# A graph-attention layer on one core: a hand-fetched tile in every super, and the one-hot written in fp32 by VectorE behind the merge

**Profiler page.** One profiled execution on the slowest core, in us unless ns is written; L12 is line 12 of the kernel. 1 busy time (PEld: TensorE's weight loads), 2 busy tenths in 40 slices (PEclk: granted clock), 3 DMA queues, 4 the chain that ended last, 5 costly groups with the idle time before them and its releaser, 6 DMA issues.

```text
span 3090.6 us, 46636 instructions
## 1 busy us (share of the span) xinstructions
PE 1475.3 (48%) x8371; PEld 1230.6 (40%) x8372; DVE 1577.2 (51%) x4485; ACT 776.9 (25%) x2304; POOL 1535.7 (50%) x1635
## 2 busy tenths in 40 slices
PE   2524555455454364363553533544544544444555
PEld 2423444344343353352442433433534434433444
DVE  2545555554454553553644545545545545545557
ACT  1432222222122221221221222212222222222223
POOL 6414555554554464554563654544644544545520
PEclk6755665655555555555555665655555555565656
DMA  4542222222222222221222222222222222222221
GB/s 142 177 137 71 75 63 77 77 62 68 77 68 61 74 72 59 77 69 56 80 70 67 72 65 72 69 61 77 70 61 77 67 61 78 64 60 79 68 64 36
DMA packets 131275, 230.42 MB, mean 75 GB/s; under 512 B 45539, under 2 KB 90231, under 8 KB 124215
## 3 DMA queue, kind: packets, MB, share of 16 engines
q0 software_dynamic: 51968, 109.76, 14.0%
q1 hardware_dynamic: 44075, 87.75, 8.6%
q10 hardware_dynamic: 34932, 30.38, 3.0%
HBM read 182.03 MB, written 45.71 MB: 74 GB/s over the span
## 4 chain that ended last, share of the span: by engine, by line
SPq 51%; issue 37%; DVE 3%; another core or an unknown queue 2%; PE 2%; DMA 1%; ACT 1%; ACTq 1%; DVEq 0%
SPq L340 41%; SPq L95 6%; DVE bank_rn L874 1%; DMA flag_mem<-resets 1%; SPq L465 1%; SPq L400 1%; SPq L405 1%; PE bank_rn L1422 1%; SPq L477 1%; ACT gath L1155 1%; SPq L482 0%; SPq L333 0%; DVE zz L625 0%; PE bank_w L1479 0%
## 5 line engine op out<-in xcount | busy, mean ns | idle before, releaser
L584 POOL DMA_INDIRECT gath<-h_table,idx x1576 | 1488.6, 945 | 1422.9 <-issue 453.7
L1455 PE MATMUL bank_s<-s_live,onehot_bits 128*128 128x24 bf16 x1672 | 90.4, 181 | 746.1 <-ACT onehot_bits L1297 408.3
L1269 ACT ACTIVATE ab<-ab_log 128x8 f32<-128x8 f32 x209 | 43.6, 208 | 1523.2 <-DVE ab_log L921 811.3
L1479 PEld LDWEIGHTS bank_p<-vals,onehot 128*128 128x128 f32 x1664 | 379.5, 328 | 109.9 <-issue 97.4
L1479 PE MATMUL bank_p<-vals,onehot 128*128 128x137 f32 x1664 | 411.5, 437 | 21.1 <-issue 20.4
L1455 PEld LDWEIGHTS bank_s<-s_live,onehot_bits 128*128 128x128 bf16 x1672 | 77.4, 108 | 777.7 <-ACT onehot_bits L1297 419.8
L874 DVE TENSOR_TENSOR_SCAN bank_rn<-flag_mem,bank_rn 16x1024 f32<-16x1024 bf16 x52 | 118.7, 2282 | 516.2 <-DMA flag_mem<-resets 485.7
L1479 PEld LDWEIGHTS bank_w<-vals,onehot 128*128 128x128 f32 x1664 | 318.0, 281 | 91.6 <-issue 63.4
L1479 PE MATMUL bank_w<-vals,onehot 128*128 128x137 f32 x1664 | 344.6, 385 | 19.4 <-DVE vals L994 9.8
L1440 PE MATMUL bank_rn<-ident,rows_mem 16*128 16x16 f32 x416 | 47.9, 249 | 557.6 <-DVE rows_mem L878 520.2
L1422 PEld LDWEIGHTS bank_rn<-w_edge_bd,ef 128*128 128x128 f32 x1664 | 290.8, 274 | 45.7 <-issue 34.0
(11 more groups left out here) (189 smaller groups left out, 1714.9 us busy)
## 6 DMA issues: line engine op xcount, KB each, us to landing
ef<-in_edges SPq DMA_DIRECT2D x52, 1024.0 KB
gath<-h_table SPq DMA_DIRECT2D x3256, 0.5 KB
out_x<-x_all ACTq DMA_DIRECT2D x210, 128.0 KB
gath<-h_table,idx POOLq DMA_INDIRECT x1576
gath<-h_table ACTq DMA_DIRECT2D x1480, 0.5 KB
x_all<-in_x SPq DMA_DIRECT2D x14, 448.0 KB
out_x<-x_all SPq DMA_DIRECT2D x14, 448.0 KB
h_table<-gath SPq DMA_DIRECT2D x11, 462.0 KB
```

Source lines behind the costliest of these rows:

```text
L584: e.indirect_dma_start(gath[:, q * GPS + g, t * ROW:(t + 1) * ROW], None, table, bass.IndirectOffsetOnAxis(idx[:, q, g * TILES + t:g * TIL ...
L1455: ins = e.matmul(s2e[buf][:, t * S2W:(t + 1) * S2W], onehot_t[:, t, :], s2_live[:, :], start=True, stop=True)
L1479: ins = e.matmul(half_p[q], onehot[q][:, t, :], vals[q][:, t, :], start=(t == 0), stop=(t == TILES - 1))
```

**Old kernel.**

| | before |
|---|---|
| median of 3 runs | 3079.87 us (3077.82 to 3085.32) |
| the profiled execution's own time | 3092.51 us |
| its span | 3090.6 us |
| granted TensorE clock, mean | 0.591 of full speed |
| busy PE / PEld | 1475.3 (48%) / 1230.6 (40%) us |
| busy DVE | 1577.2 us (51%) |
| busy ACT | 776.9 us (25%) |
| busy POOL | 1535.7 us (50%) |
| chain that ended last | SPq 51%, issue 37%, DVE 3%; by line SPq L340 41% |

**Task.**

```python
h = relu(layernorm(x)) @ W_node.T                 # (nodes, 4, 32)
e = (edge_attr_64 @ W_edge.T)                     # (edges, 4, 32)
att = sum(concat([h[src], h[dst], e], -1) * a, -1)
att = where(att > 0, att, 0.2 * att)
m = maximum(segment_max(att, dst), 0.0)
ex = exp(att - m[dst])
denom = segment_sum(ex, dst) + (num_edges - deg)[:, None] * exp(-m)
out = x + segment_sum((ex / denom[dst])[:, :, None] * h[src], dst)
```

**Patch.** The fourth super of each ring turn also gets its hand-fetched tile, so all supers from the fourth on have one. Of its 128 rows SyncE issues 80 (28, 28, 24) and ScalarE 48 (8, 8, 8, 24 beside the four steps). VectorE writes the one-hot directly in fp32; that instruction moves from ahead of the normalisation to behind the merge and the additions to `x_all` (`past_window`), and VectorE's load of its record behind the multiplication of the rows. ScalarE's cast `widened` is gone. ScalarE's register loads of the offsets are split from the issue: the first part is loaded ahead of its rows, the others behind the store of the step before; the stage work of `beside` runs in another order.

```diff
-HAND_QS = (1, 2, 3)
+HAND_QS = (0, 1, 2, 3)
-SP_PARTS, ACT_PARTS = (32, 28, 28), (8, 8, 8, 16)
+SP_PARTS, ACT_PARTS = (28, 28, 24), (8, 8, 8, 24)
+ACT_LOADS = ACT_PARTS
...
-        def rows_by_hand(e, landed, q, first, count):
-
-            offs = load(nc, e, hand_offs[0:1, q, first:first + count],
+        def row_offsets(e, q, first, count):
+
+            return load(nc, e, hand_offs[0:1, q, first:first + count],
                         [WINDOWS * P * ROW_BYTES - ROW_BYTES] * count)
+
+        def rows_by_hand(e, landed, q, first, offs):
+
             for k, off in enumerate(offs):
...
             def one_hot(buf, slot, offset, col):
 
                 e.scalar_tensor_tensor(
-                    out=onehot_b[buf][:, :, :],
+                    out=onehot[buf][:, :, :],
...
-                    wait(e, s_of, s)
-                    s_col = s + 3
-                    one_hot(1 - q, *((slot_b, off_b) if q == 0 else (slot_c, off_c)), s_col)
-                    if q == 0:
-                        slot_c, off_c, w_past0, w_past1, slot_d, off_d = load(
...
                     ).then_inc(s_v, 1)
+                    if q == 0:
+                        slot_c, off_c, w_past0, w_past1, slot_d, off_d = load(
...
                     if beside[q][1]:
                         beside[q][1]()
 
                     merge(q, s, s_1)
                     past_window((w_past0, w_past1)[q], s, s_1)
 
+                    s_col = s + 3
+                    one_hot(1 - q, *((slot_b, off_b) if q == 0 else (slot_c, off_c)), s_col)
                     rescale(q, s, s_1)
...
                     matched(s_2)
+                    if beside[q][1]:
+                        beside[q][1]()
+                    factors(s, s_1)
+                    if beside[q][0]:
+                        beside[q][0]()
+                    store((past_0, past_1)[q], s_1)
                     if beside[q][2]:
                         beside[q][2]()
-                    factors(s, s_1)
-                    widened(1 - q, s, s_2)
-                    if beside[q][0]:
-                        beside[q][0]()
-                    if beside[q][1]:
-                        beside[q][1]()
-                    store((past_0, past_1)[q], s_1)
...
-            def widened(buf, s, count):
-                wait(e, s_oh, count)
-                wait(e, s_b, s)
-                e.copy(onehot[buf][:, :, :], onehot_b[buf][:, :, :]).then_inc(s_of, 1)
...
+                def load_rows(k):
+
+                    offs.extend(row_offsets(e, next_q, SP_ROWS + len(offs), ACT_LOADS[k]))
+
+                def rows_ahead(k):
+
+                    if not by_hand:
+                        return
                     if k == 0:
                         wait(e, released, b + 1)
                         settle(e)
                         e.wait_ge(d_hand_offs, (b + 1 - HAND_FIRST) * 16 + 16)
                         settle(e)
-                    rows_by_hand(e, d_hand_act, next_q, SP_ROWS + sum(ACT_PARTS[:k]), ACT_PARTS[k])
+                        load_rows(0)
+                    at = sum(ACT_PARTS[:k])
+                    rows_by_hand(e, d_hand_act, next_q, SP_ROWS + at, offs[at:at + ACT_PARTS[k]])
+
+                def rows_behind(k):
+
+                    if by_hand and k < 3:
+                        load_rows(k + 1)
+
+                def parts(k, extra=None):
+
+                    return extra, lambda: rows_ahead(k), lambda: rows_behind(k)
 
                 walk(nc, e, bounds, b - 1, pair,
-                     ((None, None, lambda: by_hand(0)),
-                      (lambda: z_places(b, slot0), None, lambda: by_hand(1)),
-                      (None, None, lambda: by_hand(2)), (step_3, None, lambda: by_hand(3))))
+                     (parts(0), parts(1, lambda: z_places(b, slot0)), parts(2), parts(3, step_3)))
```

More of the change, by code:

```diff
@@ L151, in build @@
         bits_mem = sb("onehot_bits", [P, 3, TILES, P], BF16)
-        onehot_b = [bits_mem[:, i, :, :] for i in range(2)]
         onehot_t = bits_mem[:, 2, :, :]
@@ L314, in build @@
             "DVE", "s_", "s2 xy lk dd mc oh v mn da db dg am tp ac dn rc no ou")
-        s_ex, s_de, s_e, s_of, s_ab, s_sl, s_sn, s_un, s_nd = own_sems(
-            "ACT", "s_", "ex de e of ab sl sn un nd")
+        s_ex, s_de, s_e, s_ab, s_sl, s_sn, s_un, s_nd = own_sems(
+            "ACT", "s_", "ex de e ab sl sn un nd")
         s_t, s_a, s_b = own_sems("PE", "s_", "t a b")
@@ L518, in feed @@
                     if by_hand:
-                        rows_by_hand(e, d_hand_sp, next_q, sum(SP_PARTS[:k]), rows)
+                        first = sum(SP_PARTS[:k])
+                        rows_by_hand(e, d_hand_sp, next_q, first, row_offsets(e, next_q, first, rows))
             next_edges(0)
@@ L977, in pair @@
                             [P, TILES, HEADS]), op0=ALU.max, op1=ALU.mult).then_inc(s_mc, 1)
-                    wait(e, s_of, s)
-                    s_col = s + 3
-                    one_hot(1 - q, *((slot_b, off_b) if q == 0 else (slot_c, off_c)), s_col)
-                    if q == 0:
-                        slot_c, off_c, w_past0, w_past1, slot_d, off_d = load(
-                            nc, e, dve_rec[0:1, bass.ds(u, 1), 0:6].rearrange(
-                                "p a c -> p (a c)"),
-                            [SLOTS - 1, P, SPARE, SPARE, SLOTS - 1, P])
                     if beside[q][0]:
@@ L1001, in pair @@
                     ).then_inc(s_v, 1)
+                    if q == 0:
+                        slot_c, off_c, w_past0, w_past1, slot_d, off_d = load(
+                            nc, e, dve_rec[0:1, bass.ds(u, 1), 0:6].rearrange(
+                                "p a c -> p (a c)"),
+                            [SLOTS - 1, P, SPARE, SPARE, SLOTS - 1, P])
                     if beside[q][1]:
@@ L1081, in _ @@
             off_0, _, slot_1, off_1 = load(nc, e, first_rec[0:1, :], [P, SPARE, SLOTS - 1, P])
+            wait(e, n_terms, TERMS + 2)
             one_hot(0, 0, off_0, 2)
@@ L1314, in feed @@
                 next_i, next_q = (i, q + 1) if q + 1 < RING else (i + 1, 0)
-                def by_hand(k):
-                    if final or not handed(next_i, next_q):
+                by_hand = not final and handed(next_i, next_q)
+                offs = []
+                def load_rows(k):
+                    offs.extend(row_offsets(e, next_q, SP_ROWS + len(offs), ACT_LOADS[k]))
+                def rows_ahead(k):
+                    if not by_hand:
                         return
@@ L1336, in _ @@
             matched(1)
-            wait(e, s_oh, 1)
-            e.copy(onehot[0][:, :, :], onehot_b[0][:, :, :]).then_inc(s_of, 1)
             z_maxima(0, 0)
```

**Effect.** The kernel now needs 5.6% more time.

| | before | after |
|---|---|---|
| median | 3076.94 us (10 runs) | 3243.25 us (9 runs) |
| ratio | | 1.0558 (95% interval 1.0528 to 1.0588) |
| span of the profiled execution | 3090.6 us | 3266.5 us |
| busy ACT | 776.9 us | 579.0 us |
| busy POOL | 1535.7 us | 1525.3 us |

A forecast was written before the change was run, and what follows sets the result against it. The prediction took SyncE's stream of row transfers to bound the kernel: 3080 us + 240 us for longer supers, less a little if SyncE issues faster, savings landing in waits, gave about 3310 us, range 3160 to 3430.

The forecast's parts named there:

- The limit: SyncE's stream of row transfers bounds the kernel where the change acts; four supers take 225.3 us of it.
- The super's length: SyncE's stream: with 80 rows in every super, a super should take 60 to 62 us instead of 56.3.
- The price of an added row: SyncE's stream: a row of the full super costs 0.62 us; longer supers add 190 to 290 us in all.
- a little: Deduction from 3080 + 240 us, in case SyncE issues faster while GpSimd stands still.
- The savings: GpSimd's 15 us of gathers, ScalarE's 214.4 us cast, one-hot and offset loads: gain should land in the wait for flags.
- The strongest counter-case: SyncE's stream: even load ends slow stretches, rows cost 0.48 us, time about 2870 us; faster had chance 0.12.
- The flags late behind the rows: Flags for VectorE's scan stand behind the rows in SyncE's stream; VectorE waits 485.7 us, in 32 of 52 supers.

**Why the prediction was right, and where its sizes were off.**

**The limit was named rightly.** The prediction said that SyncE's stream of row transfers bounds the kernel. It does, before and after: with only the hand-fetched rows changed (a tile in every super, 80 rows for SyncE, 48 for ScalarE) the kernel took 3227.85 us, 1.0512 of the kernel before, where the whole change has 1.0558. With 16 of the 80 rows moved to ScalarE it took 2916.47 us. The main cause of the loss is that SyncE issues 320 rows in four supers instead of 264, one after the other, in a stream that had only 6.3 us to spare in four supers: a super went from 56.3 us to 60.3 us of it. Nothing is left of the light super in which SyncE had caught up (its wait for a released buffer fell from 75.2 us in 12 to 7.9 us).

**The super's length came out, but from the quickest full super.** Forecast were 60 to 62 us, from a full super of 88 rows, 65.1 us, less eight rows at 0.62 us; the trace has 60.2 us over five supers, 60.3 us over sixteen. But in the same four supers of the kernel before, the three full ones took 84.7, 66.2 and 65.1 us. The forecast started from the shortest; from their mean, 72.0 us, the same working gives some 66 us. The long super, the one behind the light super, is gone after the change (none of the sixteen takes over 61.9 us), which the forecast's sum did not reckon with. That part of the hit is luck.

**The price of an added row was too high.** The forecast was 3080 us plus 240 us, less a little: 3310 us; measured were 166 us more (3243 us), so it was 67 us too high. A super became 4.0 us longer, at the lower end of the 4 to 6 us forecast, and 4.0 us times the 49 supers that have hand-fetched rows is 196 us. The remaining 30 us are not resolved; the two profiled executions differ by 176 us, the medians by 166 us. The mis-sized term is the row. In four supers SyncE's rows went from 183.6 to 204.2 us (4 times 45.9 and 4 times 51.05): the 56 rows more cost 20.6 us, 0.37 us each, not 0.62 us. Less the 6.3 us that SyncE no longer waits, and with a remainder of 1.6 us for its other work, that is the 15.9 us by which four supers grew, from 225.3 to 241.2 us. 0.37 us is what a row costs with no gather of GpSimd beside it (0.38 us, in the last section). The gathers slow the stream, but there are about 31 of them a super before and after, so more rows share the same loss: a mean row fell from 45.9 / 66 = 0.70 us to 51.1 / 80 = 0.64 us, one register load a super included.

An estimate of what one gather costs the stream: the 84.7 us super of the kernel before had 54 gathers beside its 88 rows and the 65.1 us one 32, which is 0.9 us a gather; with half of the gathers left out of the changed kernel a super took 44.8 us instead of 60.3 us for 16 gathers fewer, 1.0 us a gather. There the same 80 rows took 36.7 us, and the kernel 2525.93 us. The prediction put the influence of GpSimd at "a little"; it is a first-order term.

**The savings were worth nothing, as forecast.** The cast that ScalarE no longer makes (214.4 us of busy time), the one-hot off the way to the products and the later loads of the offsets, with the old rows, gave 3064.58 us, a ratio of 0.9974 (0.9945 to 1.0003). They shorten steps after which VectorE waits for the flags: 485.7 us in the kernel before, 466.5 us with these savings alone. GpSimd's saving was 10 us of busy time, and GpSimd waits anyway.

**The strongest counter-case came by half.** It was that an even load ends SyncE's slow stretches and gives all rows the quickest rate seen before (32 rows in 15.44 us, 0.48 us each), for 2870 us. The slow stretch did end with the even load, but the quick rate did not come: the changed kernel's rows cost 0.64 us on average. What made that one stretch quick is open; GpSimd started ten gathers in it, so an idle GpSimd does not explain it.

**One picture behind it was too simple.** The flags late behind the rows looked like the loss itself. With the flags issued by ScalarE that wait vanished, yet the kernel still took 3141.05 us, because the edges, which stand elsewhere in SyncE's line, came late instead (441.1 us of waiting at TensorE). The wait at the flags shows where the stream's fullness is felt, not a cost that goes with it. The Trainium skill, "Perfetto Trace Analysis", section What "DMA-bound" means, names such a case: a kernel can be bound by the sequencer of the engine that issues its transfers rather than by the DMA engines. The trace agrees: SyncE's sequencer is 55% of the chain, while the DMA engines are busy 22% of the time from 1954 to 2077 us. The Trainium skill, "Perfetto Trace Analysis", section "DMA Optimizations", says that balancing the transfers over the engines that can issue them may then help; moving 16 of SyncE's 80 rows to ScalarE agrees, with a time 10% under the changed kernel's, until ScalarE's own issues hold up the factors (494.8 us).

**What to carry to other kernels.**

When a wait ends on a transfer, ask what stood ahead of it in its issuer's stream, and add up that stream for a whole period: if the issuer never waits, each issue added costs its price, and shorter steps on engines that wait for the issuer are worth nothing. Work of another engine that slows the issues is the exception: with half of GpSimd's gathers left out, the kernel took 2525.93 us instead of 3243 us. Look at the light stretch in a cycle before filling it; it may be where the fullest engine catches up. When a cycle has several stretches of the same work, compare all of them before one is taken as the price: the spread, here 65.1 to 84.7 us, is a sign that something else is being paid for. An issue added costs the marginal price, here 0.37 us, and not the mean of 0.70 us, which holds the slow-down by the gathers too.

**What the runs showed of the hardware.**

**GpSimd's gathers slow the issues of SyncE.** Sorted by hand from the changed kernel's trace (starts of consecutive rows less than 1.5 us apart, by whether a gather started within 1.1 us before or 0.2 us behind their middle), a row costs SyncE 0.38 us without a gather and 0.69 us with one. These are means: beside gathers many rows still start 0.33 us apart and others 0.7 or 1.4 us, so the slow-down is not constant. The run with half the gathers shows that the gathers are a cause and not a coincidence. Whether it is their issue or the data that they move, and in which part of the chip the two meet, no run here tells.

ScalarE's own rows are not excluded as a second cause. If it is asked as well whether ScalarE issued a row within the same 1.3 us, the means are 0.53 us without and 0.82 us with one beside a gather, and 0.37 and 0.42 us away from gathers; if only 0.5 us to either side are looked at, 0.68 and 0.71 us beside a gather. ScalarE is not the main cause: in the kernel before, the super of 84.7 us had 54 gathers and 27 of ScalarE's rows beside it, the one of 65.1 us 32 gathers and 40 of ScalarE's rows. In the changed kernel 28 rows from 2079.64 us on took 9.35 us, 0.33 us each; GpSimd waited for a buffer until 2085.55 us, ScalarE issued none of its rows, and the rows beside the three gathers that followed were as quick. No run changed ScalarE's rows with SyncE's left as they were.

**VectorE's scan starts in a pause of GpSimd.** In the changed kernel with the flags issued by ScalarE they had been issued some 60 us before the scan shown here, and TensorE's transposes, its other input, were done 6.4 us before it. Timeline of that kernel (L1450 are the transposes, L585 a gather, L875 the scan):

```profile
2115.40 1.03 PE L1450 MATMUL bank_rn<-ident,z_cols 128*16 128x128 f32 x8
...
2120.37 0.94 POOL L585 DMA_INDIRECT gath<-h_table,idx  x1 [0.30 <-issue]
...
2122.84 2.28 DVE L875 TENSOR_TENSOR_SCAN bank_rn<-flag_mem,bank_rn 16x1024 f32<-16x1024 bf16 x1 [7.47 <-remote]
...
2123.78 0.94 POOL L585 DMA_INDIRECT gath<-h_table,idx  x1 [2.48 <-remote]
```

In 46 supers the scan waited 338.6 us in all and started, in nearly all of them, 1.5 to 1.7 us behind the end of a gather, in the pause that GpSimd makes between two runs of gathers. Whether GpSimd's gathers hold it back or something else ends both, was not tried. The Trainium skill, "SBUF — State Buffer", section "Who interferes with whom", has VectorE and GpSimd contend for a shared pair of ports when VectorE reads two inputs from SBUF while GpSimd reads SBUF, or when VectorE runs in a two-port mode; a VectorE instruction with at most one SBUF input, outside those modes, does not contend. This scan reads one input from SBUF and one from PSUM, so by that rule GpSimd should not hold it, and the trace leaves open whether it does.
